# The query quarter placed behind the scores in every tile of the attention loop

## The chip, the cores and the metric

The kernel runs on one core of a Trainium2 chip. The metric is the device time of one execution in microseconds (us), the median of several runs. A second number, the span, is the time from the first to the last instruction of one profiled execution. Five engines work side by side: TensorE (PE in the rows; PEld is its weight load), VectorE (DVE), ScalarE (ACT), GpSimd (POOL) and SyncE (SP, which issues the DMAs). Each runs its instructions in the order of the program; what one engine needs of another it awaits on a semaphore.

## What is computed

A transformer block on 1024 tokens of width 512: a layer norm with modulation, grouped attention with 32 query heads and 8 key/value heads of width 128, with 4-bit weights and rotary positions, then a gated feed-forward part. The attention, cut to what matters here:

```python
q = _dequant_matmul(hidden_states, qw_q, scales_q).reshape(b, s, NH, HD).transpose(0, 2, 1, 3)
k = _dequant_matmul(hidden_states, qw_k, scales_k).reshape(b, s, NKV, HD).transpose(0, 2, 1, 3)
v = _dequant_matmul(hidden_states, qw_v, scales_v).reshape(b, s, NKV, HD).transpose(0, 2, 1, 3)
q, k = _apply_rope(q, cos, sin), _apply_rope(k, cos, sin)
scores = jnp.einsum('bhqd,bhkd->bhqk', q, k) / math.sqrt(HD)
scores = jnp.where(causal[None, None], scores, jnp.finfo(scores.dtype).min)
attn = jax.nn.softmax(scores.astype(jnp.float32), axis=-1).astype(q.dtype)
ctx = jnp.einsum('bhqk,bhkd->bhqd', attn, v)
return _dequant_matmul(ctx, qw_o, scales_o)
```

A scale belongs to 128 input rows, so each projection comes in four quarters of 128 rows, and each quarter is scaled on its own when it is added up.

## The kernel before

**The loop.** The attention is one loop over 256 tiles n. There are 8 groups (one key/value head each), 8 units in a group, 4 tiles (t = 0 to 3) in a unit. A unit is one query head and one half of the queries (512 rows): units 0 to 3 are the short half (first 512 queries, up to 512 keys), units 4 to 7 the long half (up to 1024 keys). A tile is 128 query rows. Below, (u, t) is tile t of unit u, with the group where it matters.

**PE in tile n** works in this order, written out by hand in the loop at the end of the attention phase: `scores(n + 1)` (three matmuls for each 512 keys, ended by a short mask matmul, L1274); `turn(n - 1)`, the transposes of the probabilities of the tile before (L1283, one for each 128 keys, up to four into one of two PSUM banks); `times_v`, the product of the probabilities and the values for the unit before (L1322 to L1324, three matmuls for each 128 keys, in t = 0, 1 or 2); `kv_quarter_part`, one quarter of the next group's key or value projection (short half only, L1246 and L1247); `out_block_at`, blocks of the output projection (L1356, L1357). In between stands `q_quarter_part(n)`, one quarter of the query projection of the unit three further on (two matmuls, L1246 and L1247 with wq). Where `early_query(n)` holds it comes directly behind the scores, ahead of the transposes; elsewhere behind `times_v`.

**The bank of the query quarter** is PROJ, one PSUM bank, which output blocks use too. `wait_proj` makes each use wait until the one before has been read. A block in it is read by DVE (`block_sum`, L911). The quarter of t = 0 is read by ACT (`q_first_part`, L754), those of t = 1, 2, 3 by DVE (`q_sum`, L928), in the DVE work of the next tile.

**The order of the readers** hangs on `early_query` as well. DVE in tile n: the row minimum of the scores (L963), then `q_sum` if the quarter was early, then the first part of `turn(n - 2)` (the low part of the transposed probabilities, L958), output blocks, the second part, then `q_sum` if the quarter was late, then `kv_sum` (L934). ACT in tile n: `turn(n - 2)` (the high part, L781), the exponential (L786), the first key/value quarter (L760), `q_first_part` in t = 1 if the quarter of the tile before was late, copies of output blocks (L747), the high part of the next queries in t = 0 (`q_hi`, L764), and only then, in t = 0, `q_first_part` if the quarter of this tile is early.

**Where early_query holds before the change:** in tiles with an output block in PROJ, 123 of the 244 that have a query quarter. These are the long half, (3, 2) of groups 1 to 7, and (0, 2), (1, 2), (2, 2) of group 7. In the first tiles of group 0's long half there are no blocks yet, so (4, 0), (4, 1), (4, 2) of group 0 are late.

Of the kernel before, what the change touches and what calls it, by code (L numbers as in the profile page):

```python
# [32 lines left out]
TPB = QB // P  # L33
# [36 lines left out]
NU, NT = NKV * UNITS, NKV * TILES  # L70
AHEAD_Q = 3
# [41 lines left out]
def all_blocks():  # L113

    blocks, at = [], {}
    for n in range(NT):
        slots = block_slots(n // TILES, n // TPB % UNITS, n % TPB)
        for i, (bank, engine) in enumerate(slots):
            number = all_blocks_upto(n) + i - BLOCKS_LATE
            if number >= 0:  # L120
                at.setdefault(n, []).append((number, bank, engine))
                blocks.append((number, engine))
    first = len(blocks)
    blocks += [(number, "ACT" if number in (NBLOCKS - 7, NBLOCKS - 5, NBLOCKS - 3) else "DVE") for number in range(first, NBLOCKS)]
    return blocks, at, first
# [7 lines left out]
BLOCKS, BLOCKS_AT, TAIL_BLOCK = all_blocks()  # L133
# [10 lines left out]

def early_query(n):

    return any(bank == "PROJ" for _, bank, _ in BLOCKS_AT.get(n, ()))


def proj_uses():  # L150
# [78 lines left out]
def attention_phase(nc, hT_hi, hT_lo, acc, ident, masks, kT_parts, pT_hi, pT_lo, x, z2, gates, mod_cols, raw,  # L229
# [7 lines left out]
    with ctx:  # L237
# [503 lines left out]
        def _(act):  # L741
# [121 lines left out]
            for n in range(NT):  # L863
                g, u, t, unit = place(n)
                if n >= 2:
                    turn(n - 2)
                if (u, t) in ((1, 0), (1, 2)):
                    v_hi_part(g, t // 2)
                exponential(n)
                for q in kv_quarters(n - 1) if n else []:  # L870
                    if q % KT == 0:
                        kv_first_part((n - 1) // TILES + 1, q // KT, KV_BANK[0])
                if t == 1 and unit + AHEAD_Q < NU and not early_query(n - 1):
                    q_first_part(unit + AHEAD_Q, PROJ)
                for k, bank, engine in BLOCKS_AT.get(n - 1, ()):
                    if engine == "ACT":
                        block_copy(k, BANKS[bank])
                if t == 0 and unit + 1 < NU:
                    q_hi(unit + 1)
                if t == 0 and unit + AHEAD_Q < NU and early_query(n):  # L880
                    q_first_part(unit + AHEAD_Q, PROJ)
                if (u, t) == (5, 1) and g + 1 < NKV:
                    k_hi(g + 1, 0)
                if (u, t) == (0, 1) and g:
                    k_hi(g, 1)
                for w in split_units(n):
                    ctx_hi_part(w)
                if t == 3 and unit:
                    ctx_copy(unit - 1)
# [17 lines left out]
        def _(dve):  # L907
# [266 lines left out]
            for n in range(NT):  # L1174
# [4 lines left out]
                if summed and early_query(n - 1):  # L1179
                    q_sum(w, kt, PROJ)  # L1180
# [677 lines left out]
```

## Time and profile before

| | us |
|---|---|
| median of 3 runs | 1248.49 |
| lowest, highest of the runs | 1247.74, 1252.55 |
| the profiled execution | 1247.15 |
| its span | 1245.3 |
| PE busy | 1127.1 (91% of the span) |
| DVE busy | 916.5 (74%) |
| ACT busy | 633.1 (51%) |
| POOL busy | 767.9 (62%) |

Matmuls are pipelined, so the duration of one is longer than the distance to the next: what a matmul costs is read from the distance between starts. A wait is put down to the releaser that came last. Idle time of an engine that is not the bottleneck costs nothing.

### The profile page before, as it was taken

The numbers are of one execution on the slowest core, as the hardware profiler recorded it, in microseconds if no ns is written. First come the engines' busy times: TensorE is split into PE (matmuls) and PEld (weight loads), VectorE is DVE, ScalarE is ACT, GpSimd is POOL, SyncE is SP. The second block draws the span as 40 slices with busy tenths as digits, with TensorE's granted clock in tenths as the row PEclk, the third lists the DMA queues.
The fourth block names the chain that finished last, engine by engine and source line by source line (L and its number), as shares of the span: only waits on it lengthen the run. The fifth ranks groups of instructions, "written<-read, shape, count | busy, mean of one in ns | idle before, by whom it ended". The sixth has DMA issues, their size and how long they took to land. (4 is left out here: it accounts for less than half of the span.)

```text
span 1245.3 us, 19759 instructions
## 1 busy us (share of the span) xinstructions
PE 1127.1 (91%) x6624; PEld 939.0 (75%) x6624; DVE 916.5 (74%) x1559; ACT 633.1 (51%) x1377; POOL 767.9 (62%) x589
## 2 busy tenths in 40 slices
PE   3679999999999999999999999999986888799997
PEld 3468888787878887888788878887875667588786
DVE  6768877877787777877887788777889767654534
ACT  2346556655764575457555754575554444314221
POOL 2669748965896589659965995598568443211100
PEclk9789999999999999999999999999998999899999
DMA  6213211221132122112311222122143010222222
GB/s 212 63 48 94 78 50 45 72 74 52 43 89 58 51 53 85 52 51 61 88 50 43 72 82 56 33 65 81 48 128 94 26 60 9 86 76 64 66 75 93
DMA packets 46270, 84.80 MB, mean 68 GB/s; under 512 B 7308, under 2 KB 7564, under 8 KB 46172
## 3 DMA queue, kind: packets, MB, share of 16 engines
q1 hardware_dynamic: 46172, 83.55, 23.4%
q8 instruction: 55, 0.90, 0.3%
q14 instruction: 43, 0.35, 0.1%
HBM read 60.33 MB, written 2.23 MB: 50 GB/s over the span
## 5 line engine op out<-in xcount | busy, mean ns | idle before, releaser
L781 ACT CAST pT_hi<-ps 128x512 fp32r<-128x512 f32 (+3 forms) x384 | 173.7, 485 | 247.1 <-PE ps L1283 184.2
L958 DVE TENSOR_TENSOR pT_lo<-ps,pT_hi 128x512 fp32r<-128x512 f32 (+3 forms) x384 | 210.8, 551 | 72.9 <-ACT pT_hi L781 71.5
L786 ACT ACTIVATE probs<-ps,neg_max 128x256 f32<-128x256 f32 (+7 forms) x256 | 193.7, 756 | 40.9 <-DVE neg_max L963 40.4
L963 DVE TENSOR_REDUCE neg_max<-ps 128x1 f32<-128x256 f32 (+7 forms) x256 | 190.4, 744 | 18.3 <-PE ps L1274 18.1
L1322 PE MATMUL ps<-pT_hi,v_hi 128*128 128x256 f32 x640 | 193.9, 303 | 2.8 <-ACT o_scaled L747 2.8
L911 DVE SCALAR_TENSOR_TENSOR acc<-ps,s_cols,acc 128x512 f32<-128x512 f32 x197 | 144.2, 745 | 68.2 <-PE ps L1357 67.9
L1324 PE MATMUL ps<-pT_hi,v_lo 128*128 128x256 f32 x640 | 180.1, 281 | 0.0
L1323 PE MATMUL ps<-pT_lo,v_hi 128*128 128x256 f32 x640 | 179.7, 281 | 0.0
L1283 PE MATMUL ps<-ident,probs 128*128 128x128 f32 x1152 | 171.0, 274 | 8.6 <-DVE pT_lo L958 8.6
L928 DVE SCALAR_TENSOR_TENSOR q_raw<-ps,s_cols,q_raw 128x512 f32<-128x512 f32 x192 | 142.7, 743 | 16.7 <-PE ps L1247 16.0
L1283 PEld LDWEIGHTS ps<-ident,probs 128*128 128x128 f32 x1152 | 133.1, 141 | 28.5 <-DVE pT_lo L958 11.0
L1246 PE MATMUL ps<-hT_hi,wq 128*128 128x512 f32 x256 | 122.7, 479 | 26.0 <-ACT q_raw L754 8.9
L646 POOL TENSOR_TENSOR ctx_lo<-ctx_full,ctx_hi 128x512 fp32r<-128x512 f32 x63 | 82.1, 1302 | 102.8 <-ACT ctx_hi L804 101.8
L1356 PE MATMUL ps<-ctx_hi,wo 128*128 128x512 f32 x256 | 110.6, 432 | 31.4 <-DVE q_raw L928 18.7
L1270 PE MATMUL ps<-kT_hi,qT_hi 128*128 128x512 f32 (+2 forms) x384 | 135.1, 352 | 2.0 <-DVE v_raw L934 2.0
L1271 PE MATMUL ps<-kT_lo,qT_hi 128*128 128x512 f32 (+2 forms) x384 | 134.0, 349 | 0.0
L1272 PE MATMUL ps<-kT_hi,qT_lo 128*128 128x512 f32 (+2 forms) x384 | 133.8, 348 | 0.0
L1322 PEld LDWEIGHTS ps<-pT_hi,v_hi 128*128 128x128 f32 x640 | 121.2, 189 | 7.3 <-issue 5.7
L1323 PEld LDWEIGHTS ps<-pT_lo,v_hi 128*128 128x128 f32 x640 | 121.4, 190 | 1.5
L1324 PEld LDWEIGHTS ps<-pT_hi,v_lo 128*128 128x128 f32 x640 | 121.0, 189 | 0.0
L641 POOL TENSOR_TENSOR ctx_full<-ctx_full,z 128x512 f32<-128x512 f32 x63 | 81.2, 1289 | 54.5 <-ACT ctx_full L793 53.4
L635 POOL TENSOR_TENSOR qT_lo<-roped,qT_hi 128x512 fp32r<-128x512 f32 x64 | 83.0, 1297 | 48.9 <-ACT qT_hi L764 48.6
(194 smaller groups left out, 2516.5 us busy)
## 6 DMA issues: line engine op xcount, KB each, us to landing
w_int<-in_wjobs SPq DMA_DIRECT2D x80, 256.0 KB, 2.6
gates<-q_raw SPq DMA_DIRECT2D x128, 128.0 KB, 2.3
z<-r_scratch SPq DMA_DIRECT2D x63, 256.0 KB, 3.4
raw<-in_ffn SPq DMA_DIRECT2D x28, 384.0 KB, 3.0
k_sined<-k_raw SPq DMA_DIRECT2D x32, 128.0 KB, 2.9
pT_hi_place<-in_x SPq DMA_DIRECT2D x3, 1024.0 KB, 10.1
out<-acc SPq DMA_DIRECT2D x8, 256.0 KB, 3.0
ctx_hi_place<-in_wmod SPq DMA_DIRECT2D x1, 1024.0 KB, 5.5
```

Source lines behind the costliest of these rows:

```text
L781: act.copy(turned_parts(n, j0, nj)[0], chunk_view(n, c, nj)).then_inc(turn_hi, 1)
L786: act.activation(probs_view(n), scores_view(n), ACT.Exp, bias=neg_max[:, n % 2:n % 2 + 1], scale=-1.0, accum_out=row_sum[:, unit % 2, t:t ...
L911: dve.scalar_tensor_tensor(out=out_sums(k), in0=bank, scalar=out_scale(k), in1=out_sums(k), op0=ALU.mult, op1=ALU.add).then_inc(block_summ ...
L928: dve.scalar_tensor_tensor(out=q_raw[:, w % 2, :], in0=bank, scalar=q_scale(w, kt), in1=q_raw[:, w % 2, :], op0=ALU.mult, op1=ALU.add).the ...
L958: dve.tensor_tensor(lo, chunk_view(n, c, nj), f32(hi), ALU.subtract).then_inc(turn_lo, 1)
L963: dve.tensor_reduce(neg_max[:, n % 2:n % 2 + 1], view, AX.XY if len(view.shape) == 3 else AX.X, ALU.min).then_inc(min_ready, 1)
L1270: pe.matmul(out, qT_hi[:, unit % 2, q], kT_hi[:, c], start=True, stop=False)
L1271: pe.matmul(out, qT_hi[:, unit % 2, q], kT_lo[:, c], start=False, stop=False)
L1283: mm = pe.transpose(bank[:, j * P:(j + 1) * P], probs[:, n % 2, (j0 + j) * P:(j0 + j + 1) * P], ident[:, :])
L1322: pe.matmul(CTX[:, c], v_hi[:, j, :], pT_hi[:, at, c], start=(j == 0), stop=False)
L1323: pe.matmul(CTX[:, c], v_hi[:, j, :], pT_lo[:, at, c], start=False, stop=False)
L1324: mm = pe.matmul(CTX[:, c], v_lo[:, j, :], pT_hi[:, at, c], start=False, stop=(j == tiles - 1))
```

## The change

One line: `early_query` no longer asks whether the tile has an output block in PROJ; it holds for every tile that has a query quarter.

```diff
 def early_query(n):
 
-    return any(bank == "PROJ" for _, bank, _ in BLOCKS_AT.get(n, ()))
+    return n // TPB + AHEAD_Q < NU
```

121 tiles change: all of the short half but those named above, and (4, 0), (4, 1), (4, 2) of group 0. That is 19 in group 0, 15 in each of groups 1 to 6, and 12 in group 7. In each the two query matmuls move on PE from behind `times_v` to directly behind the scores; on DVE `q_sum` moves from behind the low parts to ahead of them; and on ACT `q_first_part` moves from tile t = 1, behind the exponential, to tile t = 0, behind `q_hi` (so ahead of t = 1's high part and exponential). No instruction is added or removed, no DMA is touched.

## Rows read from the trace of the kernel before

**Rows 1.** Windows, groups 3, 7: length, busy PE, PEld, DVE, ACT, POOL; clock, DMA.
```profile
424.13:473.22 49.09, 46.99 (x300) 39.98 (x299) 37.16 (x72) 33.31 (x80) 39.96 (x31) 1.00 0.23 60
912.44:973.24 60.80, 48.63 (x277) 38.20 (x275) 52.92 (x86) 31.58 (x76) 44.45 (x32) 0.92 0.32 92
```
**Rows 2.** Waits of PE, whole span: us in total, times, longest.
```profile
PE ps L1246 <- ACT q_raw L754: 8.9, 9, 3.8
...
PE ps L1322 <- ACT o_scaled L747: 2.8, 12, 0.2
```
**Rows 3.** Timeline of PE, (2, 2) of group 3, a late quarter: start, us.
```profile
456.09 0.23 PE L1274 MATMUL ps<-masks 128*128 128x128 bf16 x1
...
459.19 0.28 PE L1270 MATMUL ps<-kT_hi,qT_hi 128*128 128x256 f32 x1
```
**Rows 4.** Timeline of PE, (3, 2) of group 3, an early quarter.
```profile
466.65 0.23 PE L1274 MATMUL ps<-masks 128*128 128x128 bf16 x1
466.69 0.48 PE L1246 MATMUL ps<-hT_hi,wq 128*128 128x512 f32 x1
...
469.81 0.39 PE L1270 MATMUL ps<-kT_hi,qT_hi 128*128 128x512 f32 x1
```
**Rows 5.** Line L1246 on PE, whole span: duration ns least, median, greatest.
```profile
L1246 PE MATMUL ps<-hT_hi,wq x256: 388/481/796, 30.6 to 992.3; 128*128 128x512 f32 x128
...
L1246 PE MATMUL ps<-hT_hi,wv x64: 388/394/510, 49.9 to 835.2; 128*128 128x512 f32 x64
```
**Rows 6.** Timeline of PE, (2, 0) of group 3.
```profile
451.12 0.23 PE L1274 MATMUL ps<-masks 128*128 128x128 bf16 x1
...
452.03 0.36 PE L1322 MATMUL ps<-pT_hi,v_hi 128*128 128x256 f32 x1 [0.24 <-ACT o_scaled L747]
...
452.81 0.40 PE L1246 MATMUL ps<-hT_hi,wq 128*128 128x512 f32 x1
...
453.28 0.39 PE L1246 MATMUL ps<-hT_hi,wv 128*128 128x512 f32 x1
```
**Rows 7.** Timeline of ACT, the same stretch of group 3.
```profile
451.74 0.65 ACT L764 CAST qT_hi<-roped 128x512 fp32r<-128x512 f32 x1
452.25 0.63 ACT L781 CAST pT_hi<-ps 128x512 fp32r<-128x512 f32 x1
...
453.48 0.69 ACT L754 ACTIVATE q_raw<-ps,s_cols 128x512 f32<-128x512 f32 x1
```
**Rows 8.** Timeline of DVE, the same stretch of group 3.
```profile
452.91 0.69 DVE L958 TENSOR_TENSOR pT_lo<-ps,pT_hi 128x512 fp32r<-128x512 f32 x1 [0.49 <-ACT pT_hi L781]
453.94 0.75 DVE L934 SCALAR_TENSOR_TENSOR v_raw<-ps,s_cols,v_raw 128x512 f32<-128x512 f32 x1 [0.34 <-PE ps L1247]
454.61 0.55 DVE L963 TENSOR_REDUCE neg_max<-ps 128x1 f32<-128x384 f32 x1
455.07 0.28 DVE L958 TENSOR_TENSOR pT_lo<-ps,pT_hi 128x128 fp32r<-128x128 f32 x1
455.27 0.74 DVE L928 SCALAR_TENSOR_TENSOR q_raw<-ps,s_cols,q_raw 128x512 f32<-128x512 f32 x1
```
**Rows 9.** Timeline of PE, (1, 1) of group 3.
```profile
443.35 0.51 PE L1246 MATMUL ps<-hT_hi,wq 128*128 128x512 f32 x1 [0.57 <-ACT q_raw L754]
...
443.92 0.40 PE L1246 MATMUL ps<-hT_hi,wk 128*128 128x512 f32 x1
```
**Rows 10.** Timeline of ACT, (1, 0) and (1, 1) of group 3.
```profile
441.63 0.62 ACT L781 CAST pT_hi<-ps 128x512 fp32r<-128x512 f32 x1
...
442.57 0.72 ACT L754 ACTIVATE q_raw<-ps,s_cols 128x512 f32<-128x512 f32 x1
```
**Rows 11.** Timeline of PE, (0, 0) of group 3.
```profile
425.92 0.66 PE L1283 MATMUL ps<-ident,probs 128*128 128x128 f32 x4 [1.06 <-DVE pT_lo L958]
...
427.48 0.39 PE L1246 MATMUL ps<-hT_hi,wq 128*128 128x512 f32 x1
```
**Rows 12.** Timeline of DVE, (0, 0) of group 3.
```profile
424.00 1.40 DVE L911 SCALAR_TENSOR_TENSOR acc<-ps,s_cols,acc 128x512 f32<-128x512 f32 x2
```

## Prediction

> **What bounds the kernel now.** I read the windows of the stage that changes first. In the short half of group 3 PE is busy 46.99 of 49.09 us, at the full granted clock; DVE and ACT have room (37.16 and 33.31). So in groups 1 to 6 a cost or a gain on PE counts in full, and what can be won there at most is the 2 us in which PE waits. Group 7 is otherwise: its short half takes 60.80 us, of which DVE is busy 52.92 and PE 48.63; there DVE sets the pace [rows 1]. The waits of PE come next. Two of them touch the moved step: the quarter waits for ACT's reading of the quarter of t = 0, and `times_v` waits for ACT's copy of an output block [rows 2]. The list counts only idle time between matmuls whose modelled ends overlap the next start, so I went on to the timeline, tile by tile, and took group 3 as the pattern for groups 1 to 6.
>
> **The price of the place itself.** Nothing is added, so the first question is whether the two matmuls cost the same in both places. The kernel has both, with the same work: (2, 2) is late, (3, 2) early; each has the quarter, two transposes, twelve `times_v` matmuls, a value quarter and a block, and no wait. From the mask matmul to the next scores the late one takes 459.19 - 456.09 = 3.10 us, the early one 469.81 - 466.65 = 3.16 [rows 3, 4]. So early costs 0.06 us. Where it lies: the quarter behind the short mask matmul starts 0.04 us after it and then lasts 0.48 [rows 4], and over the kernel the median of the query quarter is 481 ns against 394 ns for the value quarter, which stands behind long matmuls [rows 5]. The difference, 0.09, is the upper bound of this price; the lower is 0, if a better hidden transpose or key quarter pays all of it back. I take 0.06, the row of the like tile. It falls on PE, and nothing covers it where PE has no wait.
>
> The Trainium skill, page "TensorE: Matmul & The Clock Gate", part 2 ("What happens when you issue a matmul"), says that weight loads are pulled ahead of running matmuls, so that the next weights load while this matmul runs. By that alone the place of a matmul in the stream would cost nothing, and the sum below would lose all of its 5.8 us; The trace doesn't agree: less is hidden behind a short matmul [rows 3 to 5].
>
> **The first tile of units 2 and 3.** In (2, 0) `times_v` starts only at 452.03, after the transposes, held by ACT's block copy. The quarter then takes 0.47 of PE at 452.81 [rows 6]. Moved ahead it runs at 451.16 for 0.57 (that long from a start to the next matmul after a wait [rows 9]), the four transposes follow in about 0.4, and `times_v` starts at about 452.1: 0.1 later, but without 0.47 behind it. **Gain 0.4**, cover found. But ACT now reads this quarter directly behind `q_hi`, which lets go at 452.25, ahead of the high part and the exponential, and no longer at 453.48 [rows 7]. The reading takes ACT some 0.6, so the high part slides to 452.85 and ends at 453.5. DVE takes it up then and not at 452.91; its next `kv_sum` goes from 453.94 to about 454.15, the minimum from 454.61 to 454.8. The low part no longer stands between the minimum and `q_sum` (0.2 from 455.07 to 455.27), so `q_sum` starts at 455.3 and ends at 456.05 instead of 456.01 [rows 8]. That is too late for PE: with 0.4 won and 0.06 paid, its mask matmul of the tile after comes at 456.09 - 0.34 = 455.75, and the quarter of (2, 2), now early, must wait for `q_sum`, the last reader of its bank. A second thing adds to it: in (1, 3) the transposes now come behind the quarter, so the high part, exponential and block copy on ACT start up to 0.2 later. So **0.3 to 0.5 is given back; I take 0.35**. Queued behind that wait on PE are the transposes, `times_v` and all that follows. Unit 3 has the same pattern ((3, 2) is early already, with the same wait for `q_sum`). Together -0.05 for each of the two units; bounds -0.4 (nothing given back) and +0.3 (0.7 given back).
>
> **(1, 1).** Here the quarter waits for ACT until 443.35, and the key quarter starts at 443.92 [rows 9]. ACT reads the quarter of t = 0 at 442.57; with the change it does so where it now does the high part, at 441.63, and lets go at about 442.4 [rows 10]. The quarter can start at 442.45, 0.9 earlier, but the six `times_v` matmuls (452.81 - 452.03 = 0.78 for as many in (2, 0) [rows 6]) and a transpose, 0.85 in all, which lay inside that wait, now come behind it. 442.45 + 0.57 + 0.85 = 443.87 against 443.92: **nothing won**.
>
> **(0, 0).** PE waits here until 425.92 for a turn bank, with the first four transposes done; the quarter comes at 427.48 [rows 11]. Early, it stands ahead of these transposes, and its bank is PROJ, which DVE reads last in the two block sums that end at 425.40 [rows 12]. So PE idles until 425.45, quarter 0.57, four transposes 0.4, and the second four start at 426.45 and not at 425.92: 0.55 later, less 0.47 that leaves its old place. **+0.1.** ACT stands on its reading of this quarter until 426.9, and with it the high part and one exponential; the scores that need it come two tiles later, so that is covered.
>
> DVE's reordering elsewhere costs nothing in my sum: `q_sum` comes earlier than needed and the low parts later, by 0.7 at most, while the turn bank is wanted a whole tile later. No DMA moves. SP's swap of the query halves stands in t = 1 behind a store of reciprocals that keeps its time, and POOL's rotary steps come behind that, so neither starts earlier.
>
> **The sum.** Price of the place: in groups 1 to 6 it falls on 13 tiles each (15 less (0, 0) and (1, 1)), 78 in all; in group 0 on 18 of 19 (its very first has nothing to be moved past): 96 x 0.06 = 5.8 us. Waits: 6 x (0.1 - 0.05 - 0.05) = 0. Group 7: its 12 tiles are paced by DVE, whose work stays; 0, between -2 (half of the 3.8 us of the longest wait for ACT's reading [rows 2] let through) and +1 (12 x 0.09). Total **+5.8 us**: 1247.15 + 5.8 = 1252.9 on the profiled execution's own time. That execution is 1.3 below the median of the three runs; by the median it would be 1254.3. Two of the three runs lie at 1247.7 and 1248.5, so I put the forecast between the two, **1253.5 us**.
>
> **The rivals.**
> 1. *The cover holds.* The quarters of (2, 2) and (3, 2) don't wait, because DVE's chain is shorter than I worked out. Then 12 x 0.35 = 4.2 is not given back: +1.6, about 1249. For it: the chain misses the PE by only 0.3, and several of its steps are known to 0.1. Against it: ACT in that stretch has hardly a gap [rows 7].
> 2. *The new wait costs more than the old one.* Mechanism: ACT's early reading pushes the high part, this the low part on DVE, this `q_sum`, and PE stands at the quarter of t = 2. It decides against the change once `q_sum` ends over 0.4 us after the mask matmul. At 0.7 in units 2 and 3 and 0.35 in unit 1 it is 5.8 + 6 x (0.7 + 0.35) = +12.1, about 1260. For it: unit 1 has no margin by the same chain. Against: PE's lead shrinks with each wait, which ends the spread.
> 3. *The place costs nothing* (the weight load stays hidden in the early place too): 0 in all, about 1248. Against it: the like tiles, and the longer quarters behind the mask [rows 3 to 5]. The page of the Trainium skill named above would give this case.
> 4. *The waits of PE are really filled.* Of the 2.1 us without PE in each short half [rows 1], half goes and the place costs little: 6 x -1.05 - 2 in groups 0 and 7 = -8, about 1240. Against it: (0, 0) and (1, 1) hold most of that idle time, and both wait on a reader that the quarter waits for too.
>
> **How the numbers follow.** My forecast has 0.46, rival 1 0.22, rival 2 0.18, rival 3 0.08, rival 4 0.06. 0.5% of this kernel, 6.2 us, is about what a measurement can tell from no change; the forecast is just inside, so I split its chance 0.27 within and 0.19 slower. Within: 0.27 + 0.22 + 0.08 = 0.57. Slower by more: 0.19 + 0.18 = 0.37. Faster: 0.06. The range, 1247 to 1260, takes in rivals 1 to 3 up to the price 0.09 (96 x 0.03 = 2.9 above the forecast); rival 4 and the far end of rival 2 are left out.
>
> **What would show it.** In the changed kernel's timeline: the query quarter 0.04 behind the mask matmul in all short-half tiles, and a median near 481 ns for nearly all of them; (2, 1) to (2, 2) with PE waiting for `q_sum` some 0.3 us, and no wait for the block copy in (2, 0) and (3, 0); in (0, 0) PE waiting for a block sum (L911) and not for the low part; in (1, 1) the same end of the wait for ACT. The short half of group 3 should take about 49.9 us against 49.09. I am wrong if it is under 49.2 (cover held or the place is free) or above 50.6 (the chain through ACT costs more), or if the difference lies in the long half or in group 7.

## The result, and the profile after

| | before | after |
|---|---|---|
| median of the runs, us (4 and 4) | 1249.36 | 1254.24 |
| lowest, highest | 1247.74, 1252.55 | 1252.40, 1255.22 |
| ratio, 95% interval | | 1.0036 [1.0020, 1.0052] |
| the profiled execution | 1247.15 | 1252.4 |
| its span | 1245.3 | 1250.6 |

The changed kernel is slower by 0.36%, 4.5 us (2.5 to 6.5), and the forecast was 1253.5. The total came out as forecast; its parts did not, and most of what follows is about that.

First the windows of the changed kernel that answer to [rows 1], group 3's short half, its long half, group 7's short half, its long half (length, busy PE, PEld, DVE, ACT, POOL; clock, DMA):

```profile
425.15:474.93 49.78, 48.09 (x300) 40.17 (x299) 37.05 (x72) 33.18 (x80) 40.36 (x32) 1.00 0.22 59
474.93:526.00 51.07, 48.77 (x302) 40.81 (x300) 40.60 (x63) 27.84 (x58) 38.46 (x29) 1.00 0.24 68
914.52:979.06 64.54, 49.36 (x277) 38.79 (x276) 53.73 (x87) 30.61 (x76) 43.57 (x32) 0.89 0.31 86
979.06:1050.46 71.40, 60.41 (x375) 49.96 (x374) 52.48 (x82) 32.59 (x67) 28.60 (x22) 1.00 0.14 42
```

and the same long half of group 7 in the kernel before:

```profile
973.24:1046.70 73.46, 61.69 (x376) 50.92 (x374) 53.34 (x83) 32.35 (x67) 28.67 (x22) 0.98 0.14 40
```

The short half of group 3 went from 49.09 to 49.78 us, close to the 49.9 of the forecast. Group 7's short half grew by 3.74 and its long half gave 2.06 of it back.

For the rest I took the distance between the mask matmuls of neighbouring tiles in both traces, tile by tile. The differences repeat from group to group within some 0.05 us, but for (4, 3) with -0.31 in group 6, so one table of means stands for groups 1 to 6 (after less before, us):

| t | unit 0 | unit 1 | unit 2 | unit 3 | unit 4 |
|---|---|---|---|---|---|
| 0 | +0.03 | +0.07 | **-0.26** | **-0.26** | +0.05 |
| 1 | +0.06 | **-0.08** | +0.05 | +0.05 | 0 |
| 2 | +0.03 | +0.05 | **+0.38** | **+0.32** | +0.01 |
| 3 | +0.06 | +0.06 | +0.06 | +0.07 | **-0.5** |

Units 5 to 7 are the same within 0.02. The balance of the profiled execution:

| part | forecast | measured |
|---|---|---|
| short halves, groups 1 to 6 | +4.7 | +4.1 |
| long halves, groups 1 to 6 | 0 | -2.5 |
| group 0 | +1.1 | +0.5 |
| group 7 | 0 | +1.7 |
| behind the attention | 0 | +1.5 |
| sum | +5.8 | +5.3 |

The last part is not the change's. All of it lies behind the last attention tile, in a stretch with the same instructions, where the granted clock differs; after, and before:

```profile
1050.46:1092.86 42.40, 31.55 (x177) 27.17 (x177) 28.20 (x50) 16.67 (x28) 12.93 (x11) 0.88 0.18 62
```

```profile
1046.70:1087.70 41.00, 30.23 (x178) 26.19 (x178) 28.24 (x50) 16.77 (x28) 12.95 (x11) 0.92 0.19 65
```

From the last mask matmul to the last matmul it takes either 192.4 to 192.6 us or 193.9 to 194.1, whichever kernel it is: the former in three of the twelve profiles of this study (before, mask_inside, pair06_kcos), the latter in nine.

The waits of PE, the whole span (us in total, times, longest):

```profile
PE ps L1246 <- DVE acc L911: 10.7, 14, 1.1
...
PE ps L1246 <- DVE q_raw L928: 8.1, 5, 4.5
...
PE ps L1246 <- ACT q_raw L754: 2.5, 7, 0.4
...
PE ps L1283 <- DVE pT_lo L958: 1.2, 3, 0.4
```

and one of them before:

```profile
PE ps L1246 <- DVE acc L911: 3.0, 7, 0.4
```

Against [rows 2], the wait for ACT's reading fell from 8.9 to 2.5, and `times_v`'s wait for the block copy is gone. In their place stand waits for block sums (10.7 and not 3.0: the quarter of (0, 0), where PE stood at the transposes before) and for `q_sum` (8.1).

### The profile page after: what moved, and what is told of

The parts are those of the page before. It is cut to its first block and busy times, and to the rows that moved or that the text cites. A ratio compares the mean times of both kernels' runs of the same rounds, so it can differ in the third digit from the quotient of the medians.

```text
span 1250.6 us, 19759 instructions
## 1 busy us (share of the span) xinstructions
PE 1137.1 (91%) x6624; PEld 942.5 (75%) x6624; DVE 912.2 (73%) x1559; ACT 632.2 (51%) x1377; POOL 766.6 (61%) x589
## 5 line engine op out<-in xcount | busy, mean ns | idle before, releaser
L1283 PE MATMUL ps<-ident,probs 128*128 128x128 f32 x1152 | 168.4, 273 | 1.2 <-DVE pT_lo L958 1.2
L1283 PEld LDWEIGHTS ps<-ident,probs 128*128 128x128 f32 x1152 | 139.8, 141 | 33.0 <-DVE pT_lo L958 1.9
L1246 PE MATMUL ps<-hT_hi,wq 128*128 128x512 f32 x256 | 127.2, 497 | 32.8 <-DVE acc L911 10.7
```

The costliest lines, as they stand in the source:

```text
L1283: mm = pe.transpose(bank[:, j * P:(j + 1) * P], probs[:, n % 2, (j0 + j) * P:(j0 + j + 1) * P], ident[:, :])
```

## The experiments

Each kernel was timed against the kernel before on the same chip, so ratios are compared, not medians. Lines are shifted by 2 to 5 where an edit adds some. Tile differences are against the kernel before, in groups 1 to 6.

**1. ACT reads late again.** To see whether the new wait in (2, 2) comes through ACT's early reading, only that reading was put back to t = 1.

```diff
-                if t == 1 and unit + AHEAD_Q < NU and not early_query(n - 1):
+                if t == 1 and unit + AHEAD_Q < NU and not early_read(n - 1):
...
-                if t == 0 and unit + AHEAD_Q < NU and early_query(n):
+                if t == 0 and unit + AHEAD_Q < NU and early_read(n):
```

(`early_read` is the old condition.)

> The changed kernel, but ACT reads the quarter of t = 0 where it did before the change (in t = 1, behind the exponential). PE and DVE keep the new order. Theory A (ACT's early reading pushes the high part, the low part on DVE and q_sum, and so makes PE wait in (2, 2) and (3, 2)): that wait, 0.3 us in each of groups 1 to 6, goes; in its place the quarter of t = 1 waits for ACT: about 0.5 in (0, 1), 0.9 in (1, 1), 0.2 in (2, 1) and (3, 1). In all about 1.2 us more than the changed kernel in each group, so some 8 us slower than it, about 1262. Rival B (the wait in (2, 2) is only PE coming earlier than DVE's q_sum can, whatever ACT does): (2, 2) and (3, 2) keep their 0.3.

Measured: 1264.28 us, ratio 1.0118 [1.0098, 1.0139]. (2, 2) and (3, 2) cost +0.05 and -0.01 and no longer +0.38 and +0.32: the wait there is gone, and the timeline of group 3 has the quarter of (2, 2) directly behind its mask matmul (PE, then DVE):

```profile
461.72 0.23 PE L1279 MATMUL ps<-masks 128*128 128x128 bf16 x1
461.76 0.47 PE L1251 MATMUL ps<-hT_hi,wq 128*128 128x512 f32 x1
460.66 0.75 DVE L933 SCALAR_TENSOR_TENSOR q_raw<-ps,s_cols,q_raw 128x512 f32<-128x512 f32 x1
```

PE comes to (2, 2) 0.14 us later here, mostly because (2, 1) is longer, but `q_sum` starts 3.83 us behind the mask matmul of (2, 0) (456.83) and not 4.29 as in the changed kernel, and these 0.46 us alone are more than the wait of 0.30. So the chain ACT's reading, high part, low part, `q_sum` is confirmed as the cause of the wait. In exchange the quarters of t = 1 wait for the late reading ((0, 1) +0.56, (1, 1) +0.73, (2, 1) and (3, 1) +0.20), which costs more. By the traces it is 7.6 us over groups 1 to 6 against the changed kernel, near the forecast, and 5.2 us in group 7, which the forecast left out.

**2. The first tiles alone.** If (2, 0) gains by itself, the gain should be there without the rest.

```diff
+    if n // TPB % UNITS in (1, 2) and n % TPB == 0:
+        return True
     return any(bank == "PROJ" for _, bank, _ in BLOCKS_AT.get(n, ()))
```

> The kernel before, with the early quarter in t = 0 of units 1 and 2 alone. Theory A: (1, 1) loses its wait for ACT (0.7 us less) since the six P-times-V matmuls still come ahead of its late quarter, (2, 0) keeps its gain of 0.25, (1, 0) pays 0.07, and nothing waits in (2, 2), whose quarter is late: 0.9 us less in each of groups 1 to 6, 5.4 in all, about 1244. The phase between DVE and GpSimd in (4, 3) may add or take 0.5 in each group. Rival B (whatever PE wins in the short half is taken back by DVE or ACT in the next tiles): within 1 us of the kernel before, about 1249.

Measured: 1251.41 us, ratio 1.0014 [1.0001, 1.0026]. A miss: (2, 0) became 0.11 longer, and (1, 1) only 0.15 shorter. The gain of (2, 0) needs the change in (1, 3) as well: its quarter waits for `q_sum` of t = 3, which here still stands behind the low part on DVE (first line). And in (1, 1) the wait for ACT did go, but PE waits a little further on, for a key quarter's sum that stands behind the same chain (PE, then DVE, group 3):

```profile
451.33 0.50 PE L1248 MATMUL ps<-hT_hi,wq 128*128 128x512 f32 x1 [0.30 <-DVE q_raw L930]
...
443.99 0.63 PE L1306 MATMUL ps<-ident,v_raw 128*128 128x128 f32 x4 [0.49 <-DVE k_raw L936]
442.49 0.69 DVE L960 TENSOR_TENSOR pT_lo<-ps,pT_hi 128x512 fp32r<-128x512 f32 x1 [1.59 <-ACT pT_hi L783]
443.10 0.74 DVE L936 SCALAR_TENSOR_TENSOR k_raw<-ps,s_cols,k_raw 128x512 f32<-128x512 f32 x1
```

**3. DVE sums late again.** The other half of the reordering undone: `q_sum` back behind the low parts (`early_sum` is the old condition).

```diff
-                if summed and early_query(n - 1):
+                if summed and early_sum(n - 1):
...
-                if summed and not early_query(n - 1):
+                if summed and not early_sum(n - 1):
```

> The changed kernel, but DVE adds the quarter where it did before the change, behind the low parts. PE and ACT keep the new order. Theory A (PE waits in (2, 2) and (3, 2) for a chain on DVE that ends with q_sum): the low part, 0.2 us, comes back into that chain; (2, 2) and (3, 2) wait 0.2 longer, (1, 2), which has no margin, 0.2 too: 0.6 in each of groups 1 to 6, some 3.6 us more than the changed kernel, about 1258. Rival B (the wait ends with something else, a block copy on ACT say): no difference in these tiles, about 1254.

Measured: 1274.06 us, ratio 1.0195 [1.0176, 1.0213]. The sign was right and the size missed by far: the short halves cost +2.3 us each where the changed kernel costs +0.7, and not through (2, 2) (+0.44) but through the first tiles, (1, 0), (2, 0), (3, 0), (4, 0) at +0.32 to +0.45 each, and (0, 2) at +0.37. The quarter of t = 0 waits there for `q_sum` of t = 3, behind a low part that itself waits for ACT (DVE, then PE, (2, 0) of group 3):

```profile
461.69 0.56 DVE L963 TENSOR_TENSOR pT_lo<-ps,pT_hi 128x384 fp32r<-128x384 f32 x1 [1.12 <-ACT pT_hi L786]
462.16 0.74 DVE L933 SCALAR_TENSOR_TENSOR q_raw<-ps,s_cols,q_raw 128x512 f32<-128x512 f32 x1
462.96 0.50 PE L1251 MATMUL ps<-hT_hi,wq 128*128 128x512 f32 x1 [0.54 <-DVE q_raw L933]
```

So DVE's reordering, which I had booked at nothing, is worth some 1.6 us a group: without it the early place doesn't work.

**4. The price of the place by itself.** Only the quarters of t = 3 go early: no reading by ACT moves, and no quarter waits.

```diff
+    if n // TPB % UNITS < HPG and n % TPB == 3:
+        return n // TPB + AHEAD_Q < NU
     return any(bank == "PROJ" for _, bank, _ in BLOCKS_AT.get(n, ()))
```

> The kernel before, with the quarters of t = 3 in units 0 to 3 early and nothing else. No reading by ACT moves and no tile here waits at the quarter. Theory A (the place has a price of 0.06 us): (0, 3), (1, 3), (2, 3), (3, 3) are 0.05 to 0.07 longer each in groups 1 to 6, the short half +0.2, over 32 tiles some +1.9 us, about 1251. Theory B (no price): these tiles are within 0.02 of the kernel before, and the time is the same, 1249.4. In either case the first tiles (2, 0) and (3, 0) gain nothing, since their quarter stays behind times_v.

Measured: 1253.88 us, ratio 1.0054 [1.0038, 1.0069]. The four tiles became 0.05 to 0.07 longer each, as theory A has it. The time is a miss all the same, +6.7 us by the ratio where theory A had 1.9: (2, 0) and (3, 0) became longer too, by 0.2 each, which neither theory had, and in the trace 2.4 us are group 7's and 1.5 lie behind the attention. In (1, 3) the transposes now come behind the quarter, so ACT's block copy of the next tile comes later, and `times_v` waits 0.44 us for it where it waited 0.24 [rows 6]:

```profile
453.78 0.36 PE L1324 MATMUL ps<-pT_hi,v_hi 128*128 128x256 f32 x1 [0.44 <-ACT o_scaled L749]
```

In the changed kernel the early quarter of (2, 0) fills this wait.

**5. Where the price lies.** The mask matmul ahead of the last scores matmul, so that a long matmul stands ahead of the quarter.

```diff
-                    pe.matmul(out, qT_lo[:, unit % 2, q], kT_hi[:, c], start=False, stop=not last)
...
-                pe.matmul(ps[:, 2 * (n % 2) + len(chunks) - 1, at:at + P], identb, maskb, start=False,
-                          stop=True).then_inc(scores_ready, 1)
+                    if last:
+                        pe.matmul(ps[:, 2 * (n % 2) + k, at:at + P], identb, maskb, start=False, stop=False)
+                    mm = pe.matmul(out, qT_lo[:, unit % 2, q], kT_hi[:, c], start=False, stop=True)
+                mm.then_inc(scores_ready, 1)
```

> The changed kernel, with the mask matmul of each tile ahead of the last scores matmul and no longer behind it, so that a long matmul and not a short one stands ahead of the early quarter. Theory A: the price of the place is the quarter's weight load, which the short mask matmul hides less of. Then the median of the query quarter on L1246 falls from about 497 ns to near 394, that of the value quarter, and the distance from the start of the quarter's first matmul to its second from 0.32 to about 0.23 us. The scores matmul that now stands behind the mask takes the same price over, so the time stays within 1252 to 1256. Theory B: the price lies in the place (what stands behind the quarter, or the wait for its bank) and not in the mask: the quarter keeps its 0.48 to 0.50 us.

Measured: ratio 1.0089 [1.0075, 1.0104]; four executions took 1256.45 (the profiled one) to 1260.97 us. A fifth took 5057.76; it is not in the ratio, and nothing here explains it. The time is above theory A's 1252 to 1256. The quarter's durations on L1246 (ns least, median, greatest), and PE at the entry of (4, 3) in group 3:

```profile
L1246 PE MATMUL ps<-hT_hi,wq x256: 387/397/796, 30.5 to 1001.4; 128*128 128x512 f32 x128
```

```profile
489.08 0.23 PE L1274 MATMUL ps<-masks 128*128 128x128 bf16 x1
489.12 0.37 PE L1275 MATMUL ps<-kT_hi,qT_lo 128*128 128x256 f32 x1
489.32 0.40 PE L1246 MATMUL ps<-hT_hi,wq 128*128 128x512 f32 x1
489.56 0.40 PE L1247 MATMUL ps<-hT_lo,wq 128*128 128x512 f32 x1
```

The query quarter fell to 397 ns (481 in [rows 5], 483 in the changed kernel), and takes 0.24 us to its second matmul and not 0.32 (452.46 to 452.78 in the changed kernel, below). But the scores matmul that stands behind the mask now takes 0.20 to the next where it took 0.12. So the price belongs to whatever follows the short mask matmul, theory A, and the short halves cost the same as in the changed kernel (+0.65 to +0.72). A single transpose, 128 columns as the mask matmul, acts alike: in the kernel before, a query quarter behind one takes 0.32 to its second matmul too (454.37 to 454.69 in (2, 1) of group 3). That it is the weight load fits the PEld rows, though no run tests it apart: behind the mask the quarter's load starts 0.04 us ahead of its matmul (455.31 and 455.35 in (2, 1) of the changed kernel), behind `times_v` 0.12 ahead (457.69 and 457.81 in (2, 2) of the kernel before), and the difference is the 0.08. That the time is longer all the same comes from (4, 3), next: 5.0 us more than in the changed kernel in the long halves of groups 1 to 6.

**6. The gain that nobody ordered: (4, 3).** The changed kernel won 0.5 us there in each of groups 1 to 5 (0.31 in group 6), in a half where nothing is changed. The same tile of group 3, before and after (PE, DVE, POOL):

```profile
488.96 0.50 PE L1356 MATMUL ps<-ctx_hi,wo 128*128 128x512 f32 x1 [0.82 <-DVE q_raw L928]
486.30 1.22 DVE L939 TENSOR_TENSOR k_raw<-k_raw,cosT 128x512 f32<-128x512 f32 x1
485.68 1.29 POOL L631 TENSOR_TENSOR roped<-gates 128x512 f32<-128x512 f32 x1
486.93 1.73 POOL L608 TENSOR_TENSOR k_sined<-k_sined,sinT 128x512 f32<-128x512 f32 x1
```

```profile
490.20 0.50 PE L1356 MATMUL ps<-ctx_hi,wo 128*128 128x512 f32 x1 [0.29 <-DVE q_raw L928]
488.07 0.68 DVE L939 TENSOR_TENSOR k_raw<-k_raw,cosT 128x512 f32<-128x512 f32 x1
486.86 1.30 POOL L631 TENSOR_TENSOR roped<-gates 128x512 f32<-128x512 f32 x1
488.12 1.77 POOL L608 TENSOR_TENSOR k_sined<-k_sined,sinT 128x512 f32<-128x512 f32 x1
```

DVE's cosine product (L939, two operands in SBUF) takes 1.22 us before and 0.68 after. Before, POOL's sum on L631 has 0.67 us left when L939 starts (485.68 + 1.29 - 486.30), and L939 takes those and 0.55 more; after, POOL has 0.09 left. POOL's next instruction in turn starts while DVE's is under way and takes 1.73 to 1.77 where POOL's others of that shape take 1.29. `q_sum` stands behind L939, and an output block on PE waits for it, 0.82 us before and 0.29 after. The short half takes 0.7 us longer, DVE's product moves by that against POOL, and misses the collision.

What shows this best is all kernels in which the product stands in (4, 3) side by side: the changed kernel, act_late, sum_late, t0_units12, t3_only and mask_inside. In each of their groups 1 to 6 the product takes from 0.54 us less to 0.61 more than in the kernel before, by how it meets POOL, and the tile differs from the kernel before by the same amount, within 0.03 us in all 36.

The product was then moved to a place where POOL doesn't meet it, first in the kernel before. This alone doesn't tell the collision from the product itself, since `q_sum` no longer stands behind either.

```diff
-                if t == 3 and u in (4, 6) and g + 1 < NKV:
-                    k_cos_part(g + 1, u // 2 - 2)
+                if (u, t) == (5, 0) and g + 1 < NKV:
+                    k_cos_part(g + 1, 0)
+                if (u, t) == (6, 3) and g + 1 < NKV:
+                    k_cos_part(g + 1, 1)
```

> The kernel before, with one DVE instruction, the cosine product of the next keys (L939), moved from the end of DVE's tile (4, 3) behind the reciprocals of (5, 0). Theory P (it takes 1.2 us there and not 0.68, because a GpSimd instruction runs when it starts, and DVE's minimum and q_sum behind it hold up PE's second block of (4, 3)): tile (4, 3) of groups 0 to 6 shorter by 0.5 to 0.9, in all 3.5 to 6 us less, 1243 to 1246. Rival Q (the block of (4, 3) waits for something else and the shorter tile of the changed kernel is chance): no difference over 0.2 in (4, 3), about 1249.

Measured: 1243.37 us, ratio 0.9951 [0.9933, 0.9970]; run again on another chip (below), 0.9934. PE's wait in (4, 3) is gone (PE, then DVE's product in (5, 0), group 3):

```profile
484.24 0.47 PE L1358 MATMUL ps<-ctx_hi,wo 128*128 128x512 f32 x1
...
484.78 0.50 PE L1358 MATMUL ps<-ctx_hi,wo 128*128 128x512 f32 x1
487.77 0.65 DVE L939 TENSOR_TENSOR k_raw<-k_raw,cosT 128x512 f32<-128x512 f32 x1
```

In each of groups 1 to 6 (4, 3) is 1.0 us shorter, (5, 0) 0.25 longer and (5, 3) 0.35 shorter. Of the 1.0 some 0.5 is the collision (the 0.5 that the changed kernel won); the rest is that the product itself stands ahead of `q_sum` no more. Group 7, where nothing was moved, took 2.0 us more in this trace, which stays open.

Then the same move in the changed kernel.

> The changed kernel, with DVE's cosine product of the next keys (L939) taken out of (4, 3) and (6, 3) and put behind the reciprocals of (5, 0) and into (6, 3), as in kcos_later. Theory A: the changed kernel's gain in (4, 3), -0.5 us in each group, is only the moved phase between DVE's product and POOL's instruction. With the product elsewhere in both kernels that gain can't be had a second time: (4, 3) costs the same as in kcos_later (within 0.1), the long halves of groups 1 to 6 are within 0.15 of kcos_later's, and what is left between the two is the short half, +0.65 to +0.75 in each of groups 1 to 6, about 1 in group 0 and 2 to 4 in group 7: 1243.4 + 4.2 + 1 + 3 = about 1251, with 1249 to 1253 as its bounds. Theory B: the gain belongs to the early quarter itself, so (4, 3) is 0.3 to 0.5 shorter than in kcos_later, and the time is about 1248.

Measured: 1247.22 us, ratio 0.9996 [0.9986, 1.0006]. (4, 3) is within 0.02 us of kcos_later's in every group, so the early quarter has no share of its own in it: theory A. The short halves of groups 1 to 6 stay +0.65 to +0.74. The time was 1.8 us under the lowest bound of theory A: I had added up 3 us for group 7, which came out at -0.7 against kcos_later in the traces, and 1 for group 0, which came out at 0.1; and the 1243.4 that I started from is a median of another chip. With the collision out of both kernels the change costs 0.45% by these ratios (0.9996 / 0.9951, each known to some 0.1 to 0.2%) and 4.3 us, 0.34%, in the traces.

Two more runs bear on it. t3_only lengthens the short half by the same 0.7 us in another way, and (4, 3) falls by 0.45 to 0.53 (0.17 in group 6). And mask_inside falls on the other side in groups 1, 3, 4 and 5, where POOL's L608 starts 0.04 to 0.10 us ahead of L939 and not behind it (DVE, POOL, PE, group 3):

```profile
489.34 1.75 DVE L939 TENSOR_TENSOR k_raw<-k_raw,cosT 128x512 f32<-128x512 f32 x1
489.26 1.28 POOL L608 TENSOR_TENSOR k_sined<-k_sined,sinT 128x512 f32<-128x512 f32 x1
492.54 0.50 PE L1357 MATMUL ps<-ctx_hi,wo 128*128 128x512 f32 x1 [1.36 <-DVE q_raw L928]
```

There L939 takes 1.75 us, and (4, 3) is 0.5 longer than before, 1.0 longer than in the changed kernel. That is where that kernel's time went.

The Trainium skill, page "SBUF — State Buffer", section "SBUF: two separate sides", states the mechanism: VectorE and GpSimd share a pair of SBUF ports, which a VectorE instruction with two SBUF inputs and a GpSimd instruction that reads SBUF take by turns as an exclusive lock, whoever starts first, for the whole instruction. The traces agree: 0.68, 1.22 or 1.75 us for one and the same product, by what is left of POOL's instruction when it starts. The page gives no such durations; they are the runs'.

**7. Can the early place be kept where it pays?** kcos_later, with the two tiles early that gain together, (1, 3) and (2, 0); and the same in groups 0 to 6 only, beside kcos_later once more.

```diff
+    if n % (TPB * UNITS) in (TPB + 3, 2 * TPB):
+        return n // TPB + AHEAD_Q < NU
     return any(bank == "PROJ" for _, bank, _ in BLOCKS_AT.get(n, ()))
```

> kcos_later with only two more early quarters in each group, (1, 3) and (2, 0). Theory A: (2, 0) gains 0.26 us in the changed kernel because DVE has read (1, 3)'s quarter early and because the late quarter leaves its place behind times_v; the loss of (2, 2), 0.32 to 0.38, is the early quarter there waiting for q_sum, and (2, 2) is late again here. So (2, 0) -0.25, (1, 3) and (2, 1) +0.05 each, (2, 2) about 0: -0.15 in each of 7 groups, about 1 us below kcos_later, 1242 to 1243. Theory B: the chain through ACT's early reading costs its 0.3 us in (2, 2) also where that quarter is late: +0.2 in each group, about 1245.

> pair_kcos with its two early quarters, (1, 3) and (2, 0), in groups 0 to 6 only. Theory A: the pair is worth 0.2 us in each of groups 1 to 6, where PE sets the pace, and costs some 0.7 to 1 us in group 7, where DVE does (there (2, 2) became 1.35 us longer). So the short half of group 7 is that of kcos_later again, within 0.2 us, groups 1 to 6 are 0.2 us shorter each, and the time is 1 to 1.5 us under kcos_later on the same chip, a ratio to the kernel before of about 0.994. Theory B: what pair_kcos costs in group 7 comes from another phase of the engines at the entry of that group, not from its own early quarters; then group 7 keeps it, and the time is that of kcos_later within 0.5 us.

> The same kernel as kcos_later, on the chip of pair06_kcos, so that the two can be compared: ratio to the kernel before 0.995, within the interval of the earlier run (0.9933 to 0.997). Theory A has pair06_kcos 1 to 1.5 us below it, theory B within 0.5 us.

Measured: pair_kcos 1241.53 us, ratio 0.9954 [0.9942, 0.9967]; pair06_kcos 1241.33 us, 0.9934 [0.9916, 0.9951]; kcos_again 1240.56 us, 0.9934 [0.9918, 0.9950]. In the tiles theory A holds: (2, 0) -0.26, (1, 3) +0.05, (2, 2) within 0.03, 0.2 us a group. In the times it can't be seen: 1.2 us in six groups is less than these runs tell apart, and pair06_kcos and kcos_again have the same ratio. In group 7 of pair06_kcos, (2, 2) stayed 0.82 longer (1.36 in pair_kcos) although neither of the pair is early there, so more than half of that comes with the phase in which the engines enter the group, theory B; over the whole of group 7 both kernels are 0.9 us shorter than kcos_later in the traces, above all because (6, 1) is 1.47 shorter. What beats both kernels is kcos_later; the pair adds nothing that the times show.

## Why the prediction was right, and where it was not

**The price of the place: right.** I took 0.06 us for each tile, from one pair of like tiles [rows 3, 4]. Tiles that have only this changed cost 0.05 to 0.07 in the mean of groups 1 to 6, but for (0, 2) with 0.03; t3_only has the same size with nothing else moved, and mask_inside shows that it follows the short mask matmul. Rival 3 falls, and with it what the page "TensorE: Matmul & The Clock Gate" of the Trainium skill would give.

**(2, 0), (3, 0) and the wait that follows: right, in the place and the size.** PE, DVE and ACT of the changed kernel in group 3; the mask matmul at the entry of (2, 0) stands at 452.43:

```profile
452.46 0.48 PE L1246 MATMUL ps<-hT_hi,wq 128*128 128x512 f32 x1
452.78 0.39 PE L1247 MATMUL ps<-hT_lo,wq 128*128 128x512 f32 x1
...
453.54 0.36 PE L1322 MATMUL ps<-pT_hi,v_hi 128*128 128x256 f32 x1
...
457.18 0.23 PE L1274 MATMUL ps<-masks 128*128 128x128 bf16 x1
457.52 0.50 PE L1246 MATMUL ps<-hT_hi,wq 128*128 128x512 f32 x1
```

```profile
454.99 0.69 DVE L958 TENSOR_TENSOR pT_lo<-ps,pT_hi 128x512 fp32r<-128x512 f32 x1 [1.72 <-ACT pT_hi L781]
...
456.72 0.74 DVE L928 SCALAR_TENSOR_TENSOR q_raw<-ps,s_cols,q_raw 128x512 f32<-128x512 f32 x1
```

```profile
453.77 0.71 ACT L754 ACTIVATE q_raw<-ps,s_cols 128x512 f32<-128x512 f32 x1
454.35 0.61 ACT L781 CAST pT_hi<-ps 128x512 fp32r<-128x512 f32 x1
```

`times_v` has no wait for the block copy. The quarter of (2, 2) starts 0.34 us behind its mask matmul and not 0.04: 0.30 given back, forecast 0.35. `q_sum` starts 4.29 us behind the mask matmul of (2, 0); the chain had it at 4.18, the difference being ACT, which comes to its reading 0.2 later (1.34 behind the mask matmul, against 1.13 worked out). The wait doesn't show in the list of waits, because the mask matmul's modelled end hides it; only the starts tell. The gain in (2, 0) is 0.26 where I had 0.34 with the price taken off. Together unit 2 costs +0.12 in (2, 0) and (2, 2), against 0.07 forecast. act_late confirms the chain, so rivals 1 and 2 fall. Rival 4 falls too: PE is without work for 1.69 us of the short half of group 3, where it was 2.10.

**(0, 0) and (1, 1): right within 0.1.** The quarter of (0, 0) starts 1.32 us behind its mask matmul, as worked out, and the tile costs +0.03 and not +0.1. (1, 1) came out at -0.08 where I had nothing: the quarter starts 0.60 behind the mask matmul against 0.72 worked out.

**"DVE's reordering elsewhere costs nothing": the sum was right, the reason too small.** It is no side effect but a condition: undone, it costs 1.6 us in each short half (sum_late), because the quarter of t = 0 waits for `q_sum` of t = 3. I had followed only the chain through (2, 2).

**"The difference lies in the long half or in group 7": this did happen.** I had named it as a sign of being wrong, and it is: the sum has no term for the long halves of groups 1 to 6, and that step failed. They gained 2.5 us, 2.9 in (4, 3) less 0.4 elsewhere. I had looked for whom a later engine makes wait and not for whom it stops colliding with; the collision stood in the trace of before, as L939 with 1.22 us, and, in the half where POOL is idle, the same line with 0.68.

**Group 7: mis-sized.** The term was 0, between -2 and +1, because its 12 tiles "are paced by DVE, whose work stays"; measured +1.7, +3.7 in the short half and -2.1 in the long. DVE's work did stay (53.73 us busy in the short half, 52.92 before [rows 1]), but the waits did not. By tile, the four t = 2 became longer, by 0.72, 0.68, 1.37 and 2.89, though their own quarters were early before too; those of t = 1 became shorter, by 2.4 together, most of it (1, 1) and (3, 1), which lost their wait for ACT's reading; t = 3 adds 0.7, and (4, 0) and (4, 1) give 1.95 back. PE's waits for `q_sum` in the quarters of t = 2 are what grew, from 4.2 to 7.7 us in the short half: the wait that I had priced in units 2 and 3 of groups 1 to 6, and left out here. The largest piece is (3, 2). PE, DVE and POOL after, from (3, 0) to (3, 2):

```profile
961.75 0.80 PE L1270 MATMUL ps<-kT_hi,qT_hi 128*128 128x512 f32 x1 [3.19 <-ACT probs L786]
...
968.03 0.80 PE L1246 MATMUL ps<-hT_hi,wq 128*128 128x512 f32 x1 [4.50 <-DVE q_raw L928]
956.31 1.57 DVE L986 TENSOR_SCALAR sinT<-wk_place,c_silu 128x512 f32<-128x512 f32 x1
...
962.46 1.65 DVE L989 SCALAR_TENSOR_TENSOR sinT<-kT_lo_place,c_silu,sinT 128x512 f32<-128x512 f32 x1
956.31 1.29 POOL L653 TENSOR_TENSOR acc<-acc,o_scaled 128x512 f32<-128x512 f32 x1 [1.27 <-ACT o_scaled L747]
...
962.28 1.27 POOL L646 TENSOR_TENSOR ctx_lo<-ctx_full,ctx_hi 128x512 fp32r<-128x512 f32 x1 [3.26 <-ACT ctx_hi L804]
```

and the same two instructions of DVE before:

```profile
952.53 1.06 DVE L986 TENSOR_SCALAR sinT<-wk_place,c_silu 128x512 f32<-128x512 f32 x1
...
958.17 0.75 DVE L989 SCALAR_TENSOR_TENSOR sinT<-kT_lo_place,c_silu,sinT 128x512 f32<-128x512 f32 x1
```

The wait for ACT's reading, 3.8 us in (3, 1) [rows 2], did go as the lower bound had it, but PE then stands 3.19 for the probabilities of the same chain, and 4.50 for `q_sum` in (3, 2), where it stood 2.74 before. On DVE these two instructions took 1.4 us more, and it is the collision of (4, 3) again: L986 takes what is left of POOL's instruction and 0.28 more (1.29 left, and 0.78 before), L989 what is left and 0.55 (1.10 left, and none before). But the 1.7 as a whole don't come from it: in all sixteen such instructions of the short half DVE spends 18.8 us after and 18.9 before. And PE comes out of its two waits at 1.2 GHz, half speed (0.43 us between matmuls and not 0.23): the granted clock in (3, 2), 13.40 us long after and 10.51 before, is

```profile
963.20:976.60 13.40, 8.88 (x30) 6.35 (x29) 9.49 (x15) 2.98 (x7) 8.44 (x7) 0.59 0.07 20
```

after, and 0.67 before, where PE came out of waits of 3.81 and 2.74 at the same 1.2 GHz. In (4, 1) it is the other way, 1.00 after and 0.82 before, and that tile is 1.08 shorter.

So the total was right partly by luck: -2.5 in the long halves, -0.6 in the short halves and -0.6 in group 0, all against the forecast, were set off by +1.7 in group 7 and by the 1.5 that the profile adds behind the attention, which has nothing to do with the change. The part that the argument was about, the short halves of groups 1 to 6, came out at +4.1 where it had +4.7.

## What to carry to other kernels

Before an instruction is moved, follow each of its readers on every engine: the move here pays in (2, 0) only because DVE's order moves with it, and what is won is given back where the next reader of the same bank ends. An instruction that takes 0.68 us in one tile and 1.22 in another, with the same operands, is a sign of two engines that block each other; a shift by half a microsecond elsewhere switches that on or off, so a change's total can hold a gain or a loss that isn't its own. Such an instruction is worth more as a target than as an accident: moving that one product gave 0.5 to 0.7%, and in (4, 3) about half of that is the collision and half that `q_sum` no longer stands behind the product, where the change that was studied costs 0.4%.

## What the runs showed of the hardware

- DVE's product of two SBUF operands (128x512 fp32) took 0.68 us alone, and what was left of POOL's instruction plus 0.55 us when POOL had started first: 1.22 with 0.67 left, 1.75 with 1.20 left. The 0.55 is the same in all twelve profiles. POOL's instruction of that shape (L608) took 1.72 to 1.81 and not 1.29 when DVE's had started first: it ended 1.12 to 1.15 us after DVE's. Both show it as a longer instruction, not as a wait. DVE's low parts of 128x512, with one operand in PSUM, took 0.67 to 0.69 us each, all 192 of them, though in about half of them POOL was at work when they started.
- The matmul behind a short mask matmul takes 0.08 us more to its successor, whichever it is: the query quarter 0.32 and not 0.24, or the scores matmul (128x256) 0.20 and not 0.12. Behind a single transpose of 128 columns the query quarter took 0.32 too.
- After waits of 3.19 and 4.50 us PE went on at 1.2 GHz; the stretch behind the attention took 192.4 to 192.6 us in three profiles and 193.9 to 194.1 in nine, with a granted clock of 0.92 and 0.88 in its first 41 us where I read it.
